# Convolution drain with a paired last round, and a new order of evictions and matmuls in the attention chunks

### Which function is being tuned?

```python
# x: (32, 128, 48, 48)
x = x + L0(gn(x))      # per-image 3x3 convolution, its weights made from the image
x = x + L1(gn(x))      # Nystrom attention, 8 heads of 16, 64 landmarks, n = 2304 tokens
# L1, per image:
q, k, v = split(seq @ w_qkv); q = q * 16 ** -0.5
q_land, k_land = means of q, k over 36 tokens each
attn1 = softmax(q @ k_land.T); attn2 = softmax(q_land @ k_land.T); attn3 = softmax(q_land @ k.T)
# pinv's start is divided by the largest column sum and row sum over ALL images and heads:
z = attn2.T / (max(col) * max(row)); 6 times: z = .25 z (13 I - xz (15 I - xz (7 I - xz)))
out = (attn1 @ z @ (attn3 @ v) + depthwise_conv_33(v)) @ w_out + b_out
```

### What does the change do?

In the drain the statistics, landmarks, scores and softmax of images 30 and 31 are handled together, with tiles and semaphores of their own, in place of two rounds one behind the other; the scores go to the right halves of banks 7 and 6. The order of the drain's work on all engines is written out anew, as is the order of bank uses. In the chunks ScalarE evicts k and v (and in the first chunk `wbd`) between the two exponentials, and TensorE runs the maxima matmuls 1 to 3 right behind the q projection, ahead of the output projection (in the first chunk, ahead of `pinv_values`).

```diff
-        late = []
-        for c, between in enumerate(((("k", 4), ("v", 4)), (("q", 0), ("k", 5)), (("v", 5), ("q", 1)), ...
+        late = (*m3_(0), ("k", 4), ("v", 4), *m3_(1), ("q", 0), *m3_(2), ("k", 5), ("v", 5), *m3_(3), ("q", 1), ("q", 2), *m3_(4), ("q", 3), ("q", 4),
+                *m3_(5), ("q", 5), *(("res", h) for h in range(NH // 2)), ("m3t", 0), ("m3t", 1), *(("res", h) for h in range(NH // 2, NH)))
...
+        PAIR = (B - 2, B - 1)
+        simp = [PS[:, bank, 256:512].rearrange("p (a j) -> p a j", a=PAIRS) for bank in (7, 6)]
...
# GpSimd
+            def spread_pair():
+                wait(e_qk, 1)
+                first = PAIR[0] - FIRST
+                p.tensor_scalar(QL[:, first:first + 2, :], qkp[:, 0], QSCALE / SEG, 1.0, ALU.mult, ALU.mult)
+                p.tensor_scalar(KL[:, first:first + 2, :], qkp[:, 1], 1.0 / SEG, 1.0, ALU.mult, ALU.mult)
+                for i in range(2):
+                    p.tensor_tensor(kbdp[:, i], ...).then_inc(e_kbd[i], 1)
+            def last_rounds():
+                t = B - 1
+                spread_keys(t - 3); x1_half_1(t - 1); rstd(t); x1_half_2(t - 1)
+                spread_heads(p, QBDb, QL[:, 0:1, :], g["hmask"]).then_inc(d_qbd, 1)
+                normalise(t - 3); spread_keys(t - 2); halo(0)
+                wait(e_var, 1)
+                p.tensor_tensor(r2[:], v2[:], mhalf[:], ALU.pow).then_inc(e_rstd, 1)
+                halo(1); spread_pair(); normalise(t - 2); halo(2)
+                normalise_pair(0); halo(3); normalise_pair(1); halo(4); halo(5)
# VectorE
+            def last_rounds():
+                t = B - 1
+                residual(t, 0); column_max(t // 4 - 1); residual(t, 1); values_out(0); statistics(t)
+                residual(t, 2); residual(t, 3); scale(t); last_sums(t); score_max(t - 3)
+                landmark_sums(t - 1); values_out(1); softmax_factor(t - 3); values_out(2)
+                statistics_pair(); values_out(3); scale_pair(); score_max(t - 2); landmark_max(0)
+                softmax_factor(t - 2); values_out(4); landmark_max(1); score_max_pair(0); landmark_max(2)
+                score_max_pair(1); softmax_factor_pair(0); values_out(5); landmark_max(3, (0, 1))
+                softmax_factor_pair(1); landmark_max(3, (2, 3)); landmark_max(4); landmark_max(5)
+                column_max(B // 4 - 1); landmark_maxima()
# ScalarE
+            def last_rounds():
+                t = B - 1
+                norm(0); x1_mean_(t - 2); norm(1); x1_square(t - 1); projected("k", 0); norm(2)
+                x1_square(t); projected("k", 1); softmax_exp(t - 3); x1_mean_(t); x1_mean_(t - 1)
+                landmarks_out(t - 2); norm(3); projected("k", 2); projected("k", 3); norm(4)
+                softmax_exp(t - 2); projected("k", 4); landmarks_pair_out(); norm(5)
+                projected("q", 0); projected("k", 5); softmax_exp_pair(0); softmax_exp_pair(1)
+                for c in range(1, NCH):
+                    projected("q", c)
...
# TensorE
+            def group_stats_pair():
+                pe.wait_ge(x1_mean, B)
+                pe.wait_ge(x1_squared, B)
+                for rows in quarters:
+                    last = mm(pS[rows, 0:8], gmat[:, rows], st[:].rearrange("p i k -> p (i k)"), start=True, stop=True)
+                last.then_inc(e_ps, 1)
+            def last_rounds():
+                t = B - 1
+                out_half(t, 0); pe.wait_ge(y_ready, 2 * B); project("k", 0); project("v", 0)
+                column_sums(t // 4 - 1); group_stats(t); out_half(t, 1); project("k", 1); project("v", 1)
+                scores(t - 3); project("k", 2); project("v", 2); landmarks(t - 2); project("k", 3)
+                group_stats_pair(); project("v", 3); scores(t - 2); landmark_max(0)
+                project("k", 4); project("v", 4); landmark_max(1); landmarks_pair(); project("q", 0)
+                landmark_max(2); project("k", 5); scores_pair(0); project("v", 5); scores_pair(1)
+                landmark_max(3); project("q", 1); project("q", 2); landmark_max(4)
+                project("q", 3); project("q", 4); landmark_max(5); project("q", 5)
+                column_sums(B // 4 - 1)
+                for h in range(NH // 2):
+                    residual(h)
+                landmark_shift()
...
# attention chunks, ScalarE
                     exp1(b, c, 0)
                     if follows:
                         project(b, "k", c)
-                    exp1(b, c, 1)
-                    if follows:
                         project(b, "v", c)
                     if c == 0:
                         act.wait_ge(wt_turned, b + 1)
                         a.copy(wbd[:], PS[:, 0, 0:128]).then_inc(wbd_ready, 1)
+                    exp1(b, c, 1)
                     if follows:
                         project(b, "q", c)
...
# attention chunks, TensorE
                     landmark_max(b, c, 0)
                     project(b, "q", c)
-                    if c >= 1:
-                        project_out(b, c - 1, True)
                     landmark_max(b, c, 1)
+                    landmark_max(b, c, 2)
+                    landmark_max(b, c, 3)
                     if c == 0:
                         pinv_values(b)
-                    landmark_max(b, c, 2)
-                    landmark_max(b, c, 3)
+                    else:
+                        project_out(b, c - 1, True)
                     values1(b, c)
```

More of the change, by code:

```diff
@@ L180, in phase_conv @@
             s("l_" + n) for n in ("xl", "land", "qk", "kbd", "sim", "max", "exp", "rc", "xs", "col_ready", "col_max"))
-        pool_gate = s("pool_gate")
+        pool_gate, pe_gate = s("pool_gate"), s("pe_gate")
         XN, kT, qT, kTb, qTb, VP, VH, RES, TM, TNP, QBDb, land_shift, pm3, m3 = (
@@ L201, in out_rows @@
             return buf.rearrange("p (h i f q w) -> p h i f q w", h=2, i=BLOCKS // 4, f=2, q=2, w=WW)[:, :, :, half, par, :]
+        m3_ = lambda c: [("m3", c * PAIRS + p) for p in range(PAIRS)]
         early = [("k", 0), ("v", 0), ("k", 1), ("v", 1), ("k", 2), ("v", 2), ("k", 3), ("v", 3)]
-        late = []
-        for c, between in enumerate(((("k", 4), ("v", 4)), (("q", 0), ("k", 5)), (("v", 5), ("q", 1)), (("q", 2), ("q", 3)), (("q", 4), ("q", 5)), ())):
-            late += [("m3", c * PAIRS + p) for p in range(PAIRS)] + list(between)
-        late += [("res", h) for h in range(NH // 2)] + [("m3t", 0), ("m3t", 1)] + [("res", h) for h in range(NH // 2, NH)]
+        late = (*m3_(0), ("k", 4), ("v", 4), *m3_(1), ("q", 0), *m3_(2), ("k", 5), ("v", 5), *m3_(3), ("q", 1), ("q", 2), *m3_(4), ("q", 3), ("q", 4),
+                *m3_(5), ("q", 5), *(("res", h) for h in range(NH // 2)), ("m3t", 0), ("m3t", 1), *(("res", h) for h in range(NH // 2, NH)))
         USE = {}
@@ L217, in rounds @@
                 one(t)
+        PAIR = (B - 2, B - 1)
+        gsegp = t_("gsegp", [C, 2])
+        kbdp = hx[:, 0:2 * NH * LM].rearrange("p (i h j) -> p i h j", i=2, h=NH)
+        free1, free2 = sum1[:].rearrange("p m s -> p (m s)"), sum2[:].rearrange("p m s -> p (m s)")
+        exp_ = [free1[:, PAIRS * LM * i:PAIRS * LM * (i + 1)].rearrange("p (a j) -> p a j", a=PAIRS) for i in range(2)]
+        xlp, qkp = free2[:, 0:2 * LM].rearrange("p (i j) -> p i j", i=2), free2[:, 2 * LM:6 * LM].rearrange("p (t i j) -> p t i j", t=2, i=2)
+        nmxp = t_("nmxp", [128, 2, PAIRS])
+        simp = [PS[:, bank, 256:512].rearrange("p (a j) -> p a j", a=PAIRS) for bank in (7, 6)]
+        e_ps, e_var, e_rstd, e_xl, e_land, e_qk = (s("e_" + n) for n in ("ps", "var", "rstd", "xl", "land", "qk"))
+        e_kbd, e_sim, e_max, e_exp, e_rc, e_xs = ([s(f"e_{n}{i}") for i in range(2)] for n in ("kbd", "sim", "max", "exp", "rc", "xs"))
         block = ph.enter_context(nc.Block())
@@ L305, in _, with normalise_pair @@
             pool.sem_inc(zeroed, 1)
+            def spread_pair():
[4 more added lines that the diff above has]
+                for i in range(2):
+                    p.tensor_tensor(kbdp[:, i], qkp[:, 1, i:i + 1, :].to_broadcast([128, NH, LM]),
+                                    pmask[:].unsqueeze(2).to_broadcast([128, NH, LM]), ALU.mult).then_inc(e_kbd[i], 1)
+            def normalise_pair(i):
+                wait(e_rc[i], 1)
+                p.tensor_tensor(XALL[:, PAIR[i] % (2 * MINE), :].rearrange("p (a j) -> p a j", a=PAIRS), exp_[i],
+                                RC[:, PAIR[i], :].unsqueeze(2).to_broadcast([128, PAIRS, LM]), ALU.mult).then_inc(e_xs[i], 1)
+            def last_rounds():
+                t = B - 1
+                spread_keys(t - 3)
+                x1_half_1(t - 1)
+                rstd(t)
+                x1_half_2(t - 1)
+                spread_heads(p, QBDb, QL[:, 0:1, :], g["hmask"]).then_inc(d_qbd, 1)
+                normalise(t - 3)
+                spread_keys(t - 2)
+                halo(0)
+                wait(e_var, 1)
+                p.tensor_tensor(r2[:], v2[:], mhalf[:], ALU.pow).then_inc(e_rstd, 1)
+                halo(1)
```

(190 more changed lines are left out.)

### What did one profiled run look like?

The page is one execution under the profiler, slowest core; times in us unless marked ns, Lnnn a source line. Parts: engine busy times, 40 slices in busy tenths (PEclk is TensorE's granted clock), DMA queues, the critical chain, the costliest instruction groups (busy, mean ns, idle before and its releaser), DMA issues. The chain is left out here.

```text
span 745.4 us, 17944 instructions; the slowest of 8 cores (738.9 to 745.4 us)
## 1 busy us (share of the span) xinstructions
PE 641.6 (86%) x6806; PEld 365.7 (49%) x6806; DVE 542.7 (73%) x1145; ACT 528.3 (71%) x1189; POOL 399.6 (54%) x372
## 2 busy tenths in 40 slices
PE   1899898899999989986679989988999899989884
PEld 0444444444444444444368875445654465446431
DVE  2798888889898889857459995675467646773376
ACT  3699999999999999966358978554755476545520
POOL 3589888898888888864315425322432243323300
PEclk9999999999999999999999999999999999999887
DMA  8342333443322333000000000000100010001001
GB/s 261 133 165 102 113 127 128 152 161 129 128 108 109 112 121 129 2 1 1 1 1 1 1 2 3 1 1 6 61 1 1 1 66 2 0 1 66 3 0 64
DMA packets 7941, 45.94 MB, mean 62 GB/s; under 512 B 688, under 2 KB 2736, under 8 KB 3376
## 3 DMA queue, kind: packets, MB, share of 16 engines
q1 hardware_dynamic: 7856, 44.79, 16.7%
HBM read 40.07 MB, written 4.72 MB: 60 GB/s over the span
## 5 line engine op out<-in xcount | busy, mean ns | idle before, releaser
L726 PE MATMUL PS<-c_FP,c_Wd 128*64 128x288 f32 x768 | 106.5, 411 | 0.7 <-ACT c_FP L553 0.7
L351 DVE SCALAR_TENSOR_TENSOR X<-PS,c_bias_o,X 128x576 f32<-128x576 f32 x128 | 98.3, 803 | 1.8 <-PE PS L695 1.8
L383 DVE TENSOR_REDUCE c_raw<-X 128x3 f32<-128x768 f32 x96 | 87.0, 931 | 0.0
L254 POOL TENSOR_TENSOR c_hx<-X 128x1152 f32<-128x1152 f32 x32 | 84.4, 2637 | 2.3 <-DVE c_wcs L390 2.0
L1392 DVE TENSOR_REDUCE M<-PS 128x8 bf16<-128x512 f32 x72 | 46.4, 686 | 52.7 <-PE PS L1642 52.7
L713 PE MATMUL PS<-X,c_wcs 128*32 128x384 f32 (+1 forms) x768 | 77.7, 495 | 1.1 <-ACT c_FP L553 0.5
L1497 ACT ACTIVATE E<-PS 128x768 f32<-128x768 f32 x48 | 38.4, 813 | 53.9 <-PE PS L1689 53.9
L1420 DVE RECIPROCAL rec<-PS 128x384 f32<-128x384 f32 x24 | 61.4, 2558 | 18.8 <-PE PS L1720 18.8
L261 POOL TENSOR_TENSOR c_sum<-X 128x1152 f32<-128x1152 f32 x31 | 71.0, 2291 | 4.9 <-issue 4.6
L527 ACT ACTIVATE junk<-X 128x2304 bf16<-128x2304 f32 x32 | 68.9, 2153 | 1.9 <-DMA X<-in_x 1.6
L726 PEld LDWEIGHTS PS<-c_FP,c_Wd 128*64 128x64 f32 x768 | 51.4, 135 | 34.1 <-ACT c_FP L553 2.8
(11 more groups left out here) (204 smaller groups left out, 1558.8 us busy)
## 6 DMA issues: line engine op xcount, KB each, us to landing
X<-in_x SPq DMA_DIRECT2D x32, 1152.0 KB, 6.3
out<-X SPq DMA_DIRECT2D x3, 1152.0 KB, 4.2
out<-X SPq DMA_DIRECT2D x1, 768.0 KB, 3.3
c_T<-in_tables SPq DMA_DIRECT2D x1, 609.5 KB, 10.7
TM<-in_skew SPq DMA_DIRECT2D x1, 512.0 KB, 8.8
TNP<-in_skew SPq DMA_DIRECT2D x1, 384.0 KB, 11.4
out<-X SPq DMA_DIRECT2D x1, 384.0 KB, 2.3
K<-in_consts SPq DMA_DIRECT2D x1, 377.0 KB, 8.6
```

What stands on the lines that cost most here:

```text
L254: p.tensor_tensor(hx[:], X[:, u % XRING, 0:N // 2], X[:, u % XRING, N // 2:N], ALU.add).then_inc(x_half, 1)
L351: v.scalar_tensor_tensor(out_rows(X1[:, b % MINE, :], half, par), PS[:, O_BANK + par:O_BANK + par + 3:2, 0:YCOLS].rearrange("p h (i w) -> ...
L383: v.tensor_reduce(raw2[:, n % 2, KK * k:KK * (k + 1)], part, axis=AX.XY, op=ALU.max)
L726: last = mm(PS[64 * h:64 * (h + 1), Y_BANK + half, Y_COLS], Wd[:, m % 2, 64 * dx:64 * (dx + 1)], FP[:, i0:i0 + 2 * per - 1:2, dx:dx + WW], ...
```

### What were the times without the change?

| what | value |
|---|---|
| time, 3 runs | 748.12 us (747.51 to 749.53) |
| the profiled execution | 747.19 us, span of the slowest core 745.4 us (others from 738.9) |
| busy share of the span | TensorE 86%, VectorE 73%, ScalarE 71%, GpSimd 54% |
| granted TensorE clock, by core | 0.98 to 0.99 |
| drain: first projection of image 28 | 328.05 us |
| drain: last eviction of a residual matmul | starts at 378.04 us, 0.40 us |
| pseudo-inverse: first VectorE operation | 378.75 us |

### What did the forecast say?

It took TensorE's order to bound the attention chunks, and successive rounds, with no engine full, the drain. From 748.1 us it took 4 for the chunks and 6.5 for the drain, giving 737.6; predicted 737.5 us, range 731.5 to 744.5.

### Did it help?

Run time went down by 1.6%.

The changed kernel took 736.82 us (median of 4 runs, 735.96 to 737.10) against 748.39 us: a ratio of 0.9843, 95% interval 0.9826 to 0.986, or 11.6 us less. The profiled execution's slowest core has a span of 735.2 us (before 745.4).

A forecast was written before the change was run, and what follows sets the result against it.

The forecast's parts named there:

- The wait of the q projection: Attention chunks: TensorE idles 0.66 us before q for ScalarE's eviction of v; evicting earlier starts q about 0.6 us sooner.
- The new wait for the first maxima's reduction: Attention chunks: the second maxima matmul waits for VectorE's reduction, costing 0.1 to 0.2 us; 0.35 us a chunk remains gained.
- The first chunk of each image: First chunks, landmark product now last before the values: about 0.5 us given back each in three images, net 4 us.
- The drain: Drain, images 30 and 31 paired: one round removed, residual matmuls at 363 instead of 370 us, 6.5 us gained.
- The slower way: Reciprocal-to-maxima loop 0.2 us longer in 18 chunks, drain pair bringing nothing: about 752 us; chance of slower 0.05.

### Why was the prediction right in its total, and which of its steps were not?

The forecast was 737.5 us, 10.5 to 11 us less; the kernel took 736.8, 11.6 us less. The gain has two independent causes of about equal size. With the paired drain alone the kernel took 741.6 us against 747.2, with the new chunk orders alone 741.8. That the sum came out so near is in part luck: 6.5 us were forecast for the drain and 5.7 came with it alone, 4 for the chunks and 5.4 came with them alone, and the two misses partly cancel.

*The wait of the q projection: right.* The forecast read the chunks as bound by TensorE's order, with one visible wait of 0.66 us before the q projection, for ScalarE's eviction of v. Over the three images it was 11.4 us in 18 waits, and after the change it is gone (who waited for whom in the attention images, before and after: us in total, times, longest):

```profile
PE PS L1748 <- ACT X L1519: 11.4, 18, 0.7
```

```profile
PE PS L1875 <- DVE pm L1518: 4.8, 15, 0.3
...
PE PS L1833 <- ACT W L1675: 1.1, 3, 0.4
```

Moving the evictions alone, with nothing else changed, brought 77.04 us an image down to 73.05 and the time down by 10.8 us: 12.0 us of image time where the wait summed to 11.4.

*The new wait for the first maxima's reduction: right in kind, undersized, and with a term beside it left out.* The forecast put 0.1 to 0.2 us a chunk into the second maxima matmul's wait for VectorE; it is 0.32 (4.8 us in 15). Two timelines, first of the changed kernel, then of the kernel with the evictions alone moved, where the q projection starts at 488.97:

```profile
491.02 0.85 PE L1833 MATMUL PS<-E,W 128*32 128x384 f32 x8
491.69 0.83 PE L1835 MATMUL PS<-E,K 128*32 128x384 f32 x8
492.45 0.93 PE L1801 MATMUL PS<-X,KBD 32*128 32x384 f32 x8
492.59 2.56 DVE L1536 RECIPROCAL rec<-PS 128x384 f32<-128x384 f32 x1 [0.94 <-PE PS L1835]
...
495.72 0.91 PE L1863 MATMUL PS<-X,W 128*128 128x384 f32 x2
...
496.35 0.55 DVE L1518 TENSOR_REDUCE pm<-PS 128x1 f32<-128x384 f32 x1
```

```profile
490.94 0.85 PE L1717 MATMUL PS<-E,W 128*32 128x384 f32 x8
...
492.58 0.93 PE L1685 MATMUL PS<-X,KBD 32*128 32x384 f32 x8
```

Left out was that with the maxima matmuls ahead of the output projection the last maxima are reduced earlier, and the next chunk's scores start sooner: 1.43 us behind the start of the value matmuls (491.02 to 492.45) in place of 1.64 (490.94 to 492.58). With TensorE's order alone changed the period likewise fell by 0.21 us. That these scores had waited for the reductions is read from the program's semaphores; the trace names no releaser there. The same term is behind the undersized wait. The reduction ends 4.4 us after the value matmuls, as forecast (496.90 against 492.52), but the q projection ends at 4.11 and not at 4.35, since the scores ahead of it start sooner.

The wait also costs more than its length, because the matmul behind it no longer overlaps the end of the q projection: from the start of q to that of the values TensorE took 2.46 us (488.56 to 491.02), against 1.97 with the evictions alone moved. So the period's gain is 0.70 from the eviction, less 0.49, plus 0.21, or 0.42; measured 0.41. The forecast used 0.35, although its own terms, 0.6 less 0.1 to 0.2, give 0.4 to 0.5; that it came near is luck in part.

What bounds the changed chunk is thus the loop through VectorE: value matmuls, reciprocal, two Y operations, reduction, second maxima matmul, output projection and the next value matmuls. In the trace the second maxima matmul starts 0.06 us after the reduction's end (489.73 to 489.79), and the reciprocals follow each other in 7.16 us. With the output projection back between q and that matmul the loop is shorter, as the projection then runs during the reduction. Put back to the old order in the changed kernel, TensorE's order gave 729.9 us, by the ratios to the kernel before (0.9759 and 0.9843) some 6 us less than the whole change: three images of 1.94 us. So half of the chunk edit works against the other half.

The blocked matmul also held up the output projection, which does not need its bank: that projection starts at 490.29 us, behind the three maxima matmuls, though its input was written by 489.27 and the q projection ended at 489.47. The Trainium skill states that matmuls start and complete in program order (PSUM — Partial Sum Buffer, section "Engine vs sequencer instructions"); the trace agrees.

*The first chunk of each image: wrong.* The forecast had it give back 0.5 us, because the landmark product now comes last before the values. The step took one new wait for a price, without the waits that go: the values do wait for the copied product, 0.37 us in each of the three images (the L1833 line above), but the 0.5 us wait of q is gone there too. From the first chunk's first exponential to the second chunk's the time fell from 7.42 to 7.23 us. With the evictions alone moved it was 6.83, with TensorE's order alone changed 7.73: the forecast loss is there, 0.3 to 0.4 us, but the eviction's gain outweighs it. This is the larger miss: 1.5 us lost in the forecast, 0.6 gained in the trace. With the chunk terms together, 4 us were forecast, and 6.15 came: 0.6 in the first chunks and 5.6 behind them, where 5 were forecast.

*The drain: right but for one reading, on the core that it was read from.* The forecast had no engine full, rounds of statistics, landmarks, scores and softmax one behind the other, and a pair in place of the last two saving a round. Counted from the drain's start it had the pair's statistics at 16 us, its exponentials at 26 to 30 and the residual matmuls at 35. Measured: 16.7, 26.7 to 30.2 and 34.8. One reading contradicts its own number: it said that the pair's statistics come later than image 30's had, which were at 17.8 us; they came 1.1 us sooner. It had 6.5 us to come through; on the slowest core 6.7 did (50.70 to 43.99). That the round itself was the cost, and not the order around it, is shown by the old drain with only its last round left out: 43.5 to 44.8 us, with no reordering. Between the slowest cores that is some 6 us less, of which TensorE's own work in the round is 0.7. What the forecast did not see is that two cores had a drain of 47.73 us before, where the gain is 3.7 us. With the drain alone changed the kernel's time fell by 5.7 us.

*The slower way* (a longer loop from reciprocal to maxima, and a drain that gains nothing) did not come about: the loop does bound the changed chunk, but at 7.17 us it is shorter than the old chunk's 7.58, where 0.2 us more was feared.

### What carries over to other kernels?

Where one engine runs in a fixed order, look for the one matmul that waits and for whose eviction it waits; moving that eviction in front of longer work that nobody waits for yet was worth 0.70 us of a 7.58 us chunk. Then leave independent work between a producer and its consumer: two edits that each gain alone (4.0 and 0.5 us an image) gained only 2.05 together, since the second edit put the output projection into the loop that then set the pace. At the end of a software pipeline, where latency and not work sets the time, handle the last items as one: one round there cost some 6 us on the slowest core, of which 0.7 was TensorE's work.

### What did the runs show of the hardware that was not expected?

The same old drain took 47.73 us on two cores and 49.8 to 50.7 on the others. The granted clock differs: 0.96 over the drain with 34.05 us of TensorE busy on the first of these, 0.93 with 35.79 on the slowest core. The clock alone does not order the drains, since one core at 0.90 took 49.77 us. The changed drain is at the lower level in one stretch of 10.24 us on its slowest core (340.39 to 350.63), where the slowest core before was so for 6.83 us in two pieces:

```profile
336.58:342.58 6.00, 2.29 (x11) 1.33 (x8) 5.00 (x7) 4.64 (x16) 2.26 (x3) 0.82 0.00 0
342.58:348.58 6.00, 4.28 (x22) 2.99 (x22) 1.10 (x5) 2.86 (x7) 2.62 (x7) 0.50 0.00 0
348.58:354.58 6.00, 6.00 (x32) 3.42 (x31) 5.42 (x15) 3.16 (x13) 2.00 (x4) 0.83 0.01 3
```

In the first of the three stretches TensorE was busy for 2.29 of 6 us, and in the next the clock is 0.50 throughout, the 1.2 GHz level; a v projection takes 1.65 us there and 0.83 at full clock. The Trainium skill (TensorE: Matmul & The Clock Gate, section "What's actually happening") names these two levels, with the lower as that of an idle engine; the 0.50 agrees. How much of the drain this costs was not tried. The long first image on one core of the kernel before, 79.69 us in place of 77.04, has 6.82 us at 0.50 (446.38 to 453.20), which the other cores do not have there.
